# A down product moved behind the up product: four engine queues of a fused block reordered

## Chip, core and metric

The kernel runs on one core of a Trainium2 chip. The metric is the time of one execution in microseconds; the median of three runs is taken.

## What is computed

A transformer-like block over `u` of 4 x 2048 x 512 float32 (4 batches of 2048 tokens, 512 channels), in two halves. The first: a modulated layer norm, a sigmoid gate (512 x 512), and a linear scan over the tokens of a batch. The second, which the change is about, is a feed-forward with weights packed in four bits:

```
h = layernorm(x) * (1 + cb) + sb
gate, up = h @ w_gate, h @ w_up            # 512 -> 1408 each
y = (silu(gate) * up) @ w_down             # 1408 -> 512
x = x + gb * y / sqrt(mean(y * y) + eps)
```

## The kernel before

**Tiles and chunks.** The tokens are cut into 16 tiles of 512 (`n` = 0 to 15, four to a batch, `j` = n % 4). After a prologue (weights unpacked, first half of the block for tiles 0 to 3) comes one `step` per tile. A step works through the hidden dimension in 11 chunks of 128 (`i` = 0 to 10, `q` = 11 n + i). Each value is split in a high and a low part in TensorE's fp32r type, so a product of gate or up is 12 matmuls of 128 x 512 (`project`, lines 1325 to 1338) and a down product 8 (`down`, 1340 to 1356): four with `H1`, one for each output bank `yps[c_]`, then four with `H2`.

**The chain of a chunk.** Gate product into the single bank `gps`; sigmoid on ScalarE (`chunk_sig`, L700); gate times sigmoid on VectorE (`chunk_gs`, L1014), which frees `gps`; up product into the single bank `ups`; its product with that on VectorE (`chunk_h`, L1023), which frees `ups`; the high part `H1` on ScalarE (`chunk_h1`, L707), the low part `H2` on GpSimd (`chunk_h2`, L543); the down product; its four banks added to `acc`, three by VectorE (`evict`, L1042), one copied by ScalarE to `part` (`evict`, L723) and added by GpSimd (`add_part`, L528).

**Other work in the same queues.** Between the products stand pieces of the first half for later tiles, given by the tables `MID` and `SLOT`. `with_a` (tiles 0 to 11): layer norm, transposes `xT` and gate of tile n + 4 (chunks 0 to 3); `with_next` (tiles 0 to 10): `norm_rows` (L877 to L890) in chunks 7 and 9. `with_p` (tiles 0 to 14): for tile n + 1 the scans on VectorE (`scan`, L959; `scan_tail`, L933) and `scan_mul` on ScalarE (L674) in chunks 4 and 5; the transposes `yT` (L1291) in the slots of chunks 6, 7, 8; after each one `add_x` (L975, L983) and, once GpSimd has given the reciprocal deviation (`rstd_p`), `norm_p` (L998) into `yo`; then the transposes `hT2` (L1299), which read all four rows of `yo`:

```python
MID = {9: [("hT2", 0), ("hT2", 1)]}
SLOT = {..., 6: [("yT", 0), ("yT", 1)], 7: [("yT", 2)], 8: [("yT", 3)],
        9: [("hT2", 2), ("hT2", 3)]}
```

The first product of the next tile needs what comes out of `hT2` (`split_x`, L693, L1006).

**The order.** It is written out by hand for each engine; each engine works strictly through its own list and waits on semaphores that count finished instructions. A chunk 2 to 9 on TensorE is gate(i), down(i - 1), MID pieces, up(i), SLOT pieces. DMAs of the steps are all issued by SyncE, in a list of its own, which the change doesn't touch.

Of the kernel before, what the change touches and what calls it, by code (L numbers as in the profile page):

```python
# [15 lines left out]
def adaln_block_kernel(nc, u, a, b, c, d, gate_w, gate_b, d_lr_u, d_lr_v,  # L16
# [26 lines left out]
    NCH = HID // P  # L43
# [13 lines left out]
    with ExitStack() as ctx:  # L57
# [428 lines left out]
        def _(pool):  # L486
# [24 lines left out]
            def rstd_p(r, s):  # L511
                rstd(mvP, rsP, s, "p_mv", "p_eps", "p_rstd", 4 * r + s)
# [24 lines left out]
            def chunk_h2(n, i):  # L537

                q = NCH * n + i
                pool.wait_ge(S_["h1_ok"], q + 1)  # L540
                if q >= 2:
                    pool.wait_ge(S_["d_mm"], 4 * (q - 1))
                nc.gpsimd.tensor_tensor(H2[:, q % 2, :], S[:, q % 2, :], H1[:, q % 2, :].bitcast(F32),  # L543
                                        ALU.subtract).then_inc(S_["h2_ok"], 1)
# [24 lines left out]
            def step(n, with_a, with_p, with_next):  # L569
                for i in range(NCH):  # L570
                    if i == 0 and n:
                        add_part(n - 1, NCH - 1)
                    if i == 1 and n:
                        for s in range(NSUB):
                            final(n - 1, s)
                        for s in range(NSUB):
                            add_out(n - 1, s)
                    if with_a and i in (2, 3):
                        for e in (2 * i - 4, 2 * i - 3):
                            h_sum(n + TPB, e)  # L580
                    if 2 <= i < NCH - 1:
                        add_part(n, i - 1)
                    chunk_h2(n, i)
                    if i == NCH - 1:
                        add_part(n, NCH - 2)
                    if with_p:
                        for s in {6: (0, 1), 7: (2,), 8: (3,)}.get(i, ()):
                            rstd_p(n + 1, s)
                    if with_next and i in (7, 9):
                        rstd_a(n + TPB + 1, i - 7)  # L590
                        rstd_a(n + TPB + 1, i - 6)

            def h_sum(m, e):

                pool.wait_ge(S_["h2a_ok"], 4 * (m - TPB) + e + 1)
                if e < 2:
                    pool.wait_ge(ug_out[e], 32 * m)
                else:
                    pool.wait_ge(ug_out[e % 2], 32 * m + 16)
                nc.gpsimd.tensor_tensor(ugo[:, e % 2, :], h_hi[:, e, :].bitcast(F32),  # L600
                                        h_lo[:, e, :].bitcast(F32), ALU.add
                                        ).then_inc(S_["hsum_ok"], 1)
# [18 lines left out]
        def _(act):  # L621
# [197 lines left out]
            def step(n, j, with_a, with_p):  # L819
                m, r = n + TPB, n + 1  # L820
                for i in range(NCH):
                    if i == 2:
                        evict(n, 0)
                        if with_a:
                            split_h(m)
                    chunk_sig(n, i)
                    if i == 0 and n:
                        evict(n - 1, NCH - 1)
                    if 2 <= i < NCH - 1:
                        evict(n, i - 1)  # L830
                    if with_p and i == 5:
                        scan_mul(r, 2)
                    if with_p and i == 9:
                        h_evac(r, 0, (j + 1) % TPB)
                        h_evac(r, 1, (j + 1) % TPB)
                    if with_p and i == NCH - 1:
                        for c_ in range(DC):
                            split_x(r, c_, True)
                    chunk_h1(n, i)
                    if i == NCH - 1:  # L840
                        evict(n, NCH - 2)
                    if i == 0 and n:
                        final(n - 1)
                    if with_a and i in (0, 1):
                        x_block(m, 2 * i, j, n)
                        x_block(m, 2 * i + 1, j, n)
                    if with_a and i in (2, 3):
                        for e in (2 * i - 4, 2 * i - 3):
                            gate_sig(m, e)
                    if with_p:  # L850
                        for e in {4: (0, 1), 5: (3,)}.get(i, ()):
                            scan_mul(r, e)
                        if i == 9:
                            h_evac(r, 2, (j + 1) % TPB)
                            h_evac(r, 3, (j + 1) % TPB)
# [9 lines left out]
        def _(dve):  # L865
# [308 lines left out]
            def step(n, j, bt, with_a, with_p, with_next):  # L1174
                m, r = n + TPB, n + 1
                for i in range(NCH):
                    if i == 1 and n:
                        for s in range(NSUB):
                            final(n - 1, s)
                    chunk_gs(n, i)  # L1180
                    if i == 0 and n:
                        evict(n - 1, NCH - 1)
                    if with_a and i == 2:
                        split_h(m)
                    if 2 <= i < NCH - 1:
                        evict(n, i - 1)
                    if with_p and i == 5:
                        scan(r, 2, (j + 1) % TPB)
                    chunk_h(n, i)
                    if i == 1:  # L1190
                        evict(n, 0)
                    if with_a and i in (2, 3):
                        for e in (2 * i - 4, 2 * i - 3):
                            gated(m, e, j)
                    if with_a and i == 3 and j == TPB - 1:
                        u_total(bt + 1, m)
                    if with_a and i == 4 and j == TPB - 1:
                        new_coef(bt + 1)
                    if with_p:
                        if i == 4:  # L1200
                            scan(r, 0, (j + 1) % TPB)
                            scan(r, 1, (j + 1) % TPB)
                            scan_tail(r, 0)
                        if i == 5:
                            scan_tail(r, 1)
                            scan(r, 3, (j + 1) % TPB)
                            scan_tail(r, 2)
                            scan_tail(r, 3)
                        if i == 6:
                            add_x(r, 0)  # L1210
                            add_x(r, 1, after=0)
                            norm_p(r, 0, after=1)
                        if i == 7:
                            add_x(r, 2)
                            norm_p(r, 1, after=2)
                        if i == 8:
                            add_x(r, 3)
                            norm_p(r, 2, after=3)
                            norm_p(r, 3)
                    if with_next and i in (7, 9):  # L1220
                        norm_rows(m + 1, (i - 7) // 2)
                if with_p:
                    for c_ in range(DC):
                        split_x(r, c_)
                evict(n, NCH - 2)
# [10 lines left out]
        def _(pe):  # L1236
# [222 lines left out]
            def step(bk, n, j, bt, with_a, with_p):  # L1459
                for i in range(NCH):  # L1460
                    q = NCH * n + i
                    pe.wait_ge(S_["gs_ok"], START + q)
                    project(gps, P * i, n, i == 0, "g_mm")
                    if i == 0 and n:
                        down(n - 1, NCH - 1)
                    if 2 <= i < NCH - 1:
                        down(n, i - 1)
                    for p in MID.get(i, []):
                        if wanted(p, j, with_a, with_p):
                            piece(bk, p, n, bt)  # L1470
                    pe.wait_ge(S_["h_ok"], START + q)
                    project(ups, HID + P * i, n, i == 0, "u_mm")
                    for p in SLOT.get(i, []):
                        if wanted(p, j, with_a, with_p):
                            piece(bk, p, n, bt)
                    if i == 0 and n:
                        out_T(n - 1)
                    if i == 1:
                        down(n, 0)
                    if i == NCH - 1:  # L1480
                        down(n, NCH - 2)
# [31 lines left out]
```

## Time and profile before

| | |
|---|---|
| runs | 1795.35, 1795.88, 1796.42 us |
| median | 1795.88 us |
| profiled execution | 1797.23 us, span 1795.4 us |
| mean granted clock of TensorE | 0.981 of full speed |
| TensorE busy | 1667.7 us (93%), 7616 matmuls |
| VectorE busy | 1213.1 us (68%) |
| ScalarE busy | 650.7 us (36%) |
| GpSimd busy | 766.3 us (43%) |

The span is from the first to the last instruction. Busy time of TensorE is the union of matmuls with modelled ends; successive starts tell more than lengths. In the views an instruction stands with its line, its output and inputs, and in brackets the idle time of its engine before it with what ended it. `y_ps` are the banks of the down product, `bank` those of the pieces, `silu_up` is `S`, `h` is `H1` or `H2`, `y_out` is `yo`.

### The profile page before, as it was taken

What the parts mean: (1) busy time and instruction counts of PE and PEld (TensorE: products, weight loads), DVE (VectorE), ACT (ScalarE), POOL (GpSimd) and SP (SyncE); (2) the same over time, 40 slices, a digit from 0 to 9 for tenths busy, and PEclk for the clock granted to TensorE, in tenths of its full rate; (3) what the DMA queues carried; (4) which work ended last, traced back from release to release, by engine and by line L of the source; (5) the groups of instructions that cost most, each with busy time, mean ns of one, the idle gap of its engine ahead of it and who ended that gap; (6) DMA issues with size and microseconds to landing.
All of it is one profiled execution on the core that took longest, in us unless ns stands there. A gap on an engine that the chain in (4) does not pass through costs nothing. (4 is left out here: it accounts for less than half of the span.)

```text
span 1795.4 us, 22679 instructions
## 1 busy us (share of the span) xinstructions
PE 1667.7 (93%) x7616; PEld 1317.5 (73%) x7616; DVE 1213.1 (68%) x1948; ACT 650.7 (36%) x1163; POOL 766.3 (43%) x870
## 2 busy tenths in 40 slices
PE   6874899999999999999999999999999999999997
PEld 2332677778787777878777787877778787888885
DVE  3665576775867677586767768686776767676754
ACT  3442434334342423434242333424333333333332
POOL 1330435345453444535353454535344343434344
PEclk8987899999999999999999999999999999999999
DMA  7413021212203121210212131031212121111110
GB/s 200 149 69 112 24 90 63 83 59 93 72 36 101 59 83 60 101 64 36 100 53 82 60 111 59 36 100 54 88 54 83 59 65 59 59 60 59 60 48 24
DMA packets 78266, 131.33 MB, mean 73 GB/s; under 512 B 15667, under 2 KB 16190, under 8 KB 78150
## 3 DMA queue, kind: packets, MB, share of 16 engines
q1 hardware_dynamic: 78150, 129.88, 22.3%
q8 instruction: 61, 1.00, 0.2%
q14 instruction: 55, 0.45, 0.1%
HBM read 79.51 MB, written 50.34 MB: 72 GB/s over the span
## 5 line engine op out<-in xcount | busy, mean ns | idle before, releaser
L543 POOL TENSOR_TENSOR h<-silu_up,h 128x512 fp32r<-128x512 f32 x176 | 233.6, 1327 | 429.8 <-ACT h L707 429.8
L1331 PE MATMUL gate_ps<-ffn_x,gu_w 128*128 128x512 f32 x1408 | 358.7, 397 | 16.3 <-DVE silu_up L1014 14.6
L1331 PE MATMUL up_ps<-ffn_x,gu_w 128*128 128x512 f32 x1408 | 349.8, 390 | 0.0
L1042 DVE SCALAR_TENSOR_TENSOR y_acc<-y_ps,dn_scale,y_acc 128x512 f32<-128x512 f32 x480 | 329.7, 743 | 7.7 <-PE y_ps L1355 7.7
L528 POOL TENSOR_TENSOR y_acc<-y_part,y_acc 128x512 f32<-128x512 f32 x160 | 211.5, 1322 | 288.2 <-ACT y_part L723 288.2
L1331 PEld LDWEIGHTS gate_ps<-ffn_x,gu_w 128*128 128x128 f32 x1408 | 258.9, 189 | 70.9 <-DVE silu_up L1014 17.6
L1331 PEld LDWEIGHTS up_ps<-ffn_x,gu_w 128*128 128x128 f32 x1408 | 263.2, 188 | 54.7
L707 ACT ACTIVATE h<-silu_up 128x512 fp32r<-128x512 f32 x176 | 111.0, 631 | 490.7 <-DVE silu_up L1023 489.3
L1014 DVE SCALAR_TENSOR_TENSOR silu_up<-gate_ps,silu_up 128x512 f32<-128x512 f32 x176 | 120.6, 685 | 146.8 <-ACT silu_up L700 146.7
L1351 PE MATMUL y_ps<-h,dn_w 128*128 128x512 f32 x704 | 199.9, 401 | 19.8 <-ACT h L707 17.0
L1023 DVE SCALAR_TENSOR_TENSOR silu_up<-up_ps,silu_up 128x512 f32<-128x512 f32 x176 | 121.1, 688 | 113.1 <-PE up_ps L1336 111.4
L1355 PE MATMUL y_ps<-h,dn_w 128*128 128x512 f32 x704 | 192.0, 394 | 4.4 <-POOL h L543 3.8
L1336 PE MATMUL gate_ps<-ffn_x,gu_w 128*128 128x512 f32 x704 | 188.8, 390 | 0.0
L1336 PE MATMUL up_ps<-ffn_x,gu_w 128*128 128x512 f32 x704 | 188.6, 390 | 0.0
L1351 PEld LDWEIGHTS y_ps<-h,dn_w 128*128 128x128 f32 x704 | 128.0, 188 | 64.0 <-ACT h L707 28.6
L723 ACT ACTIVATE y_part<-y_ps,dn_scale 128x512 f32<-128x512 f32 x160 | 109.8, 686 | 155.5 <-PE y_ps L1355 155.5
L700 ACT ACTIVATE silu_up<-gate_ps 128x512 f32<-128x512 f32 x176 | 104.6, 594 | 162.5 <-PE gate_ps L1336 143.4
L1355 PEld LDWEIGHTS y_ps<-h,dn_w 128*128 128x128 f32 x704 | 130.0, 188 | 42.2 <-POOL h L543 15.7
L1336 PEld LDWEIGHTS gate_ps<-ffn_x,gu_w 128*128 128x128 f32 x704 | 132.5, 188 | 28.6
L1336 PEld LDWEIGHTS up_ps<-ffn_x,gu_w 128*128 128x128 f32 x704 | 132.1, 188 | 27.5
L600 POOL TENSOR_TENSOR ugo<-h_hi,h_lo 128x512 f32<-128x512 f32 x48 | 70.9, 1497 | 85.2 <-DVE h_lo L1050 47.0
L674 ACT ACTIVATE chan<-chan,coef 128x512 f32<-128x512 f32 x64 | 46.3, 724 | 130.2 <-DVE two L959 94.0
(124 smaller groups left out, 2010.2 us busy)
## 6 DMA issues: line engine op xcount, KB each, us to landing
rows<-in_L_attn_u_dram SPq DMA_DIRECT2D x64, 256.0 KB, 5.9
ug_scratch<-ugo SPq DMA_DIRECT2D x64, 256.0 KB, 2.8
chan<-ug_scratch SPq DMA_DIRECT2D x64, 256.0 KB, 4.3
xb<-in_L_attn_u_dram SPq DMA_DIRECT2D x64, 256.0 KB, 4.2
xnew_scratch<-xb SPq DMA_DIRECT2D x64, 256.0 KB, 2.9
xb<-xnew_scratch SPq DMA_DIRECT2D x32, 256.0 KB, 2.7
two<-xnew_scratch SPq DMA_DIRECT2D x32, 256.0 KB, 3.2
out_dram<-xb SPq DMA_DIRECT2D x32, 256.0 KB, 2.0
```

The lines of the kernel that those rows point to most:

```text
L528: nc.gpsimd.tensor_tensor(acc[:, 3, :], part[:, t % 2, :], acc[:, 3, :], ALU.add).then_inc(S_["acc_p"], 1)
L543: nc.gpsimd.tensor_tensor(H2[:, q % 2, :], S[:, q % 2, :], H1[:, q % 2, :].bitcast(F32), ALU.subtract).then_inc(S_["h2_ok"], 1)
L700: nc.scalar.activation(S[:, q % 2, :], gps[:, :], ACT.Sigmoid, scale=SHIFT_UP).then_inc(S_["sig_ok"], 1)
L707: nc.scalar.activation(H1[:, q % 2, :], S[:, q % 2, :], ACT.Copy).then_inc(S_["h1_ok"], 1)
L723: nc.scalar.activation(part[:, t % 2, :], yps[3][:, :], ACT.Copy, scale=dscale[:, 3, i:i + 1]).then_inc(S_["acc_a"], 1)
L1014: nc.vector.scalar_tensor_tensor(out=s_, in0=gps[:, :], scalar=SHIFT_UP, in1=s_, op0=ALU.mult, op1=ALU.mult).then_inc(S_["gs_ok"], 1)
L1023: nc.vector.scalar_tensor_tensor(out=s_, in0=ups[:, :], scalar=SHIFT_UP, in1=s_, op0=ALU.mult, op1=ALU.mult).then_inc(S_["h_ok"], 1)
L1042: nc.vector.scalar_tensor_tensor(out=acc[:, c_, :], in0=yps[c_][:, :], scalar=dscale[:, c_, i:i + 1], in1=acc[:, c_, :], op0=ALU.mult, op1 ...
L1331: nc.tensor.matmul(dst[:, :], w[:, k, col:col + P], X1[:, k, :], start=(k == 0 and w is W1), stop=False)
L1336: ins = nc.tensor.matmul(dst[:, :], W1[:, k, col:col + P], X2[:, k, :], start=False, stop=(k == DC - 1))
L1351: nc.tensor.matmul(yps[c_][:, :], V[:, i, P * c_:P * (c_ + 1)], H1[:, q % 2, :], start=True, stop=False)
L1355: nc.tensor.matmul(yps[c_][:, :], V[:, i, P * c_:P * (c_ + 1)], H2[:, q % 2, :], start=False, stop=True).then_inc(S_["d_mm"], 1)
```

## The change

In chunks 2 to 9 the down product of the preceding chunk is issued behind the up product, still ahead of the SLOT pieces, instead of between gate and up; the MID pieces of chunk 9 now follow the gate product directly. On VectorE the three evictions (and scan 2 in chunk 5) stand behind `chunk_h`; on ScalarE the eviction (and `scan_mul` 2) behind `chunk_h1`; on GpSimd `add_part` behind `chunk_h2`. Semaphores, buffers and counts of instructions stay.

```diff
 # GpSimd, step
+                    chunk_h2(n, i)
                     if 2 <= i < NCH - 1:
                         add_part(n, i - 1)
-                    chunk_h2(n, i)
 # ScalarE, step
                     chunk_sig(n, i)
                     if i == 0 and n:
                         evict(n - 1, NCH - 1)
-                    if 2 <= i < NCH - 1:
-                        evict(n, i - 1)
-                    if with_p and i == 5:
-                        scan_mul(r, 2)
...
                     chunk_h1(n, i)
+                    if 2 <= i < NCH - 1:
+                        evict(n, i - 1)
+                    if with_p and i == 5:
+                        scan_mul(r, 2)
 # VectorE, step
+                    chunk_h(n, i)
                     if 2 <= i < NCH - 1:
                         evict(n, i - 1)
                     if with_p and i == 5:
                         scan(r, 2, (j + 1) % TPB)
-                    chunk_h(n, i)
 # TensorE, step
                     project(gps, P * i, n, i == 0, "g_mm")
                     if i == 0 and n:
                         down(n - 1, NCH - 1)
-                    if 2 <= i < NCH - 1:
-                        down(n, i - 1)
                     for p in MID.get(i, []):
...
                     project(ups, HID + P * i, n, i == 0, "u_mm")
+                    if 2 <= i < NCH - 1:
+                        down(n, i - 1)
                     for p in SLOT.get(i, []):
```

## Rows read from the trace of the kernel before

**Rows 1.** Waits of TensorE between 200 and 1760 us: total, times, longest.

```profile
PE y_ps L1351 <- ACT h L707: 17.0, 26, 1.8
PE gate_ps L1331 <- DVE silu_up L1014: 14.6, 11, 1.5
PE bank L1299 <- DVE y_out L998: 7.0, 11, 0.7
```

**Rows 2.** Timeline of TensorE, tile 4, chunks 4 to 7: start, length, instruction, idle before.

```profile
651.70 1.07 PE L1351 MATMUL y_ps<-h,dn_w 128*128 128x512 f32 x4
...
667.16 1.20 PE L1351 MATMUL y_ps<-h,dn_w 128*128 128x512 f32 x4 [0.79 <-ACT h L707]
...
669.57 2.01 PE L1331 MATMUL up_ps<-ffn_x,gu_w 128*128 128x512 f32 x8
...
672.33 1.04 PE L1291 MATMUL bank<-ident,chan 128*128 128x128 f32 x8
...
675.97 1.07 PE L1351 MATMUL y_ps<-h,dn_w 128*128 128x512 f32 x4
...
677.78 1.98 PE L1331 MATMUL up_ps<-ffn_x,gu_w 128*128 128x512 f32 x8
```

**Rows 3.** Timeline of VectorE, tile 4, chunks 4 to 6.

```profile
653.14 2.06 DVE L1042 SCALAR_TENSOR_TENSOR y_acc<-y_ps,dn_scale,y_acc 128x512 f32<-128x512 f32 x3
...
656.44 0.69 DVE L1023 SCALAR_TENSOR_TENSOR silu_up<-up_ps,silu_up 128x512 f32<-128x512 f32 x1 [1.24 <-PE up_ps L1336]
657.04 1.28 DVE L959 TENSOR_TENSOR_SCAN two<-vecs,carry,chan 128x512 f32<-128x512 f32 x1
...
658.53 1.96 DVE L959 TENSOR_TENSOR_SCAN two<-vecs,carry,chan 128x512 f32<-128x512 f32 x1
...
667.19 2.36 DVE L959 TENSOR_TENSOR_SCAN two<-vecs,carry,chan 128x512 f32<-128x512 f32 x1
...
671.08 0.69 DVE L1014 SCALAR_TENSOR_TENSOR silu_up<-gate_ps,silu_up 128x512 f32<-128x512 f32 x1
```

**Rows 4.** Timeline of GpSimd, tile 4, chunks 4, 5, 8.

```profile
657.87 1.54 POOL L543 TENSOR_TENSOR h<-silu_up,h 128x512 fp32r<-128x512 f32 x1 [2.10 <-ACT h L707]
...
667.18 1.29 POOL L543 TENSOR_TENSOR h<-silu_up,h 128x512 fp32r<-128x512 f32 x1 [3.50 <-ACT h L707]
...
687.90 1.27 POOL L528 TENSOR_TENSOR y_acc<-y_part,y_acc 128x512 f32<-128x512 f32 x1
...
693.37 1.29 POOL L543 TENSOR_TENSOR h<-silu_up,h 128x512 fp32r<-128x512 f32 x1 [4.20 <-ACT h L707]
```

**Rows 5.** Timeline of VectorE, tile 4, chunks 7 and 8.

```profile
686.40 0.55 DVE L890 TENSOR_SCALAR rows<-rows,mvA,rsA 128x512 f32<-128x512 f32 x1 [1.00 <-POOL rsA L505]
...
687.97 1.49 DVE L890 TENSOR_SCALAR rows<-rows,mvA,rsA 128x512 f32<-128x512 f32 x1 [0.93 <-POOL rsA L505]
...
694.10 1.05 DVE L998 TENSOR_SCALAR y_out<-xb,mvP,rsP 128x512 f32<-128x512 f32 x1
...
696.10 0.72 DVE L998 TENSOR_SCALAR y_out<-xb,mvP,rsP 128x512 f32<-128x512 f32 x1 [0.96 <-POOL rsP L505]
```

**Rows 6.** Timeline of TensorE, tile 4, chunks 9 and 10.

```profile
690.11 2.11 PE L1331 MATMUL gate_ps<-ffn_x,gu_w 128*128 128x512 f32 x8 [1.26 <-DVE silu_up L1014]
...
693.35 1.20 PE L1351 MATMUL y_ps<-h,dn_w 128*128 128x512 f32 x4 [0.22 <-ACT h L707]
...
696.88 0.77 PE L1299 MATMUL bank<-ident,y_out 128*128 128x128 f32 x5 [0.63 <-DVE y_out L998]
...
697.40 2.08 PE L1331 MATMUL up_ps<-ffn_x,gu_w 128*128 128x512 f32 x8
...
701.02 2.07 PE L1331 MATMUL gate_ps<-ffn_x,gu_w 128*128 128x512 f32 x8
```

**Rows 7.** Timeline of VectorE and of TensorE, tile 12, chunks 8 and 9.

```profile
1508.36 0.76 DVE L998 TENSOR_SCALAR y_out<-xb,mvP,rsP 128x512 f32<-128x512 f32 x1 [0.96 <-POOL rsP L505]
...
1509.00 1.03 PE L1299 MATMUL bank<-ident,y_out 128*128 128x128 f32 x8
```

## The prediction

> **What bounds the kernel now.** The page's busy table comes first: TensorE is busy for most of the span, VectorE for two thirds of it, so a wait of TensorE is what can be won, and VectorE's queue is the first suspect for what sets one. The waits of TensorE come next [rows 1]: outside the prologue it loses 17.0 us waiting for `h1` ahead of a down product, 14.6 us for the gate bank ahead of a gate product, and 7.0 us for `y_out` ahead of the transposes `hT2`. The longest wait is 1.8 us; nothing is lost ahead of `up`. Then the timelines of one tile (n = 4, of the 16), read by differences of starts, since a start is measured and an end is modelled. A product advances 1.81 us for eight matmuls (675.97 to 677.78), so 0.227 each and 2.72 for gate or up [rows 2]. The waits stand at two places of a tile. In chunk 6 the down product starts 0.79 us late [rows 2], and against the cadence its two passes lose about 1.5 us: 667.16 to 669.57 is 2.41 instead of 1.81, and the start is late by 0.95 (the idle 0.79, plus a modelled end that lies 0.16 behind the cadence). In chunk 9 gate, down and `hT2` all wait [rows 6].
>
> The reader is to see who sets these waits: VectorE's queue. From scan 0 in chunk 4 (657.04) to `norm_p(3)` in chunk 9 (696.10) it is nearly never idle [rows 3, 5]. The down products wait in chunks 6 and 9 because `chunk_h` stands in that queue behind evictions and scans. They are symptoms of a late queue, and taking the wait away moves TensorE only as far as the next thing that the same queue delivers: `chan` for `yT` in chunk 6, the gate bank in chunk 9, and `y_out` for `hT2` in the middle of chunk 9.
>
> **The change part by part.** No instruction, DMA or byte is added or removed; four queues are reordered. All 8 matmuls of a down product move behind the 12 of up; VectorE's three evictions and scan 2 move behind `chunk_h`; ScalarE's eviction and `scan_mul` 2 behind `chunk_h1`; GpSimd's `add_part` behind `chunk_h2`. SP's queue keeps its order; its loads of `xb` hang on `norm_p` and go with it, and its other waits have ended long before they are needed. I follow tile 4.
>
> *Chunks 1 to 4.* `split_h` stays where it was, and TensorE had no wait there. TensorE's total of a chunk is unchanged, so gate 5 starts when it did. But eviction 3 now waits for the down product that stands behind up: it starts after up's end plus half a product. Before, it stood in the shade of up at 653.14 and scan 0 followed `h` at 657.04 [rows 3]. Now up starts at 651.70, where the down product did [rows 2], and down at 654.42; the first bank is ready at 655.78, after the first pass and one matmul of the second; the three evictions take 1.98 back to back, and scan 0 starts at 657.76: **0.72 late**.
>
> *Scans against GpSimd.* A scan that starts while GpSimd runs `h2` or `add_part` is stretched: 1.96 us for scan 1 and 2.36 for scan 3, against 1.28 for scan 0 [rows 3], and each ends 1.28 after GpSimd's instruction has all but ended [rows 4]. `h2` follows `h` by 1.43 (656.44 to 657.87), and `h(4)` can now run at 654.65, right behind up; so `h2(4)` fills GpSimd from 656.08 to 657.37, `add_part(3)` follows at 657.40, and scan 0 meets that, plus 0.73; scan 1 meets nothing, minus 0.68. So the tail of scan 0 and the gate's eviction in chunk 5 come 0.77 late. In chunk 5, `h2` and `add_part(4)` come back to back and the tail of scan 1 meets the second, plus 0.8, while scan 3 meets none, minus 1.08. VectorE's eviction of gate 6 comes **0.45 late**, at 671.53 instead of 671.08.
> The Trainium skill, "SBUF — State Buffer", section "Who interferes with whom", says that the pair of ports which VectorE and GpSimd share is an exclusive lock for a whole instruction, and that issue order decides who blocks. By this rule scan 0 waits for all of `add_part`, 0.2 us more than I take; the rows above show the block released 0.2 ahead of the recorded end.
>
> *Chunk 6.* The down product's wait is gone: 1.5 us. TensorE then reaches `yT` at 667.16 - 0.95 + 2.72 + 1.81 = 670.74, but the last tail ends at 671.6. `yT` starts at 671.66 instead of 672.33 [rows 2]: of 1.5 us saved **0.67** is left.
>
> *Chunks 7 and 8.* VectorE's sum from gate 6 to gate 8 is the same work, 0.45 late. It loses two collisions: `norm_a` of half tile 0 took 1.49 at 687.97 [rows 5] because `add_part(7)` ran at 687.90 [rows 4]; that one now stands behind `h2(8)`, which cannot start before the gate bank's eviction, so it takes the 0.55 of the one at 686.40, minus 0.94. A smaller overlap of a `norm_p` in chunk 7 goes too; I take 0.16. Together 0.45 - 0.94 - 0.16 = -0.65: gate 9, which waits for that eviction (690.11, rows 6), starts 0.65 earlier.
>
> *Chunk 9, where the change decides.* The four `norm_p` rows release the middle pair of `hT2`. `norm_p(2)` took 1.05 at 694.10 beside `h2(8)` at 693.37 [rows 4, 5]; now `h2(8)` is over by then, minus 0.28. So `norm_p(3)` ends 0.93 earlier, and up 9, at 697.40 [rows 6], starts at 696.47. But what filled the wait is gone: before, the down product of chunk 8 ran between gate 9 and `hT2` (from 693.35), and TensorE then lost only 0.63 more. Now it idles from the second transpose, about 692.5, to 695.9, and the down product's 1.81 us comes after up 9. Gate 10, at 701.02 [rows 6], starts at 701.02 - 0.93 + 1.81 = 701.90. **The tile loses 0.88**, and 0.06 more since VectorE's later end in chunk 10 delays the evictions that the next tile's first down product waits for: 0.94.
>
> *Other tiles.* Tiles 3 and 7 end a batch (waits up to 1.8, rows 1); their scan 0 stands behind `new_coef` and comes no later, so up 9 gains some 0.45 more: plus 0.5 each. Tiles 12 to 14 prepare a next tile but no further one, and had no wait in chunk 9: `hT2` ran at 1509.00, right behind the down product [rows 7]. There `yT` 3 comes earlier too, but the add of `x` that follows it stands behind eviction 7, which has moved behind down 7, so only the 0.3 of a collision is won and `norm_p(3)`, at 1508.36 [rows 7], ends near 1508.70. Up 9 gains 0.51 and the down product costs 1.81: **plus 1.3** each. Tile 11 combines both, 1.1. Tile 15 has no pieces and no wait: 0.
>
> Sum: 9 x 0.94 + 2 x 0.5 + 1.1 + 3 x 1.3 = 14.5 us. The profiled execution took 1797.2 us, its span 1795.4, the median of the runs is 1795.9; all terms are differences within the span, so I add them to the median: **1810.4**.
>
> **The rivals.**
> - *The waits are simply gone* (faster). Down's waits for `h1` and `h2` fall (17.0 us in rows 1, and some 4 for the second pass) and nothing takes their place: about 1775. It decides if `norm_p(3)` ends before the third transpose of `hT2` is due, that is 3.5 us earlier than I forecast. For it speaks that these are real idle rows and that up has none; against it that all that `hT2` needs is in the queue that sets the wait. Chance 0.07.
> - *The collisions vanish* (faster, slightly). If scans and tails never meet GpSimd in the new order, 0.73 + 0.8 a tile goes: the nine tiles come to about -0.6, the batch ends to -0.6, the last four, which TensorE's work holds, to +0.5: -4.6 in all, 1791. Half of it gives no change, 1797 to 1801. Against: `add_part` follows `h2` at once and both fall behind `chunk_h`, where the scans stand. Chance 0.11, half of it faster.
> - *More collisions* (slower than forecast). Scan 2 or 3 is met too, plus 0.7 a tile over 12 tiles: 1819 to 1824. Chance 0.12.
> - *Forecast*, 0.70: slower by about 14.5, 1804 to 1816 if no rival holds.
>
> The bounds of the unknown: the collision of scan 0 is between 0 and 1.29, that of the tail likewise; they are taken near the stretches of rows 3. Errors of 0.5 a tile on 15 tiles are 8 us. Range 1801 to 1821, which leaves out the first rival, most of the second and the end of the third. Within 0.2% (3.6 us) is no change for this kernel. Faster 0.12, same 0.07, slower 0.81.
>
> **What the changed profile would show.** (1) The wait of `y_ps` for `h1` outside chunk 0 gone, likewise for `h2`. (2) A new wait of `yT` for VectorE's `chan` in chunk 6, about 0.7 to 0.9. (3) The wait of `hT2` for `y_out` up from 7 us to some 50 in all, 3 or more at each of tiles 0 to 11 and 1.5 to 2 at tiles 12 to 14. (4) Gate 9 waiting still, as before. (5) `norm_a` in chunk 7 at 0.55 instead of 1.49. (6) Tile to tile about 0.9 longer. I am wrong if `hT2` does not wait, or if scans 0 to 3 come out much faster or slower beside GpSimd than here.

## The result and the profile after

The changed kernel takes 1840.3 us in the median of four runs (1838.0 to 1843.9) beside 1795.6 for the kernel before: a ratio of 1.0252, 95% interval 1.0232 to 1.0272, 44.7 us slower. The forecast was 1810.4 with a range to 1821: the sign was right, the size a third of what came. The profiled execution took 1838.8 us, its span 1837.0 against 1795.4. Of all executions behind the numbers of this document one is left out: it took 2637.6 us at a mean granted clock of 0.60, with VectorE's order of before.

TensorE's waits between 200 and 1800 us: who waited for whom, total, times, longest.

```profile
PE bank L1299 <- DVE y_out L998: 40.7, 30, 2.1
PE bank L1291 <- DVE chan L933: 16.7, 15, 1.7
PE gate_ps L1331 <- DVE silu_up L1014: 15.8, 11, 1.7
PE y_ps L1351 <- DVE y_acc L1042: 2.4, 15, 0.2
```

Against [rows 1]: the 17.0 us for `h1` are gone, 16.7 for `chan` stand in their place in chunk 6, gate 9 waits as before, and `hT2` waits 40.7 instead of 7.0. In outline that is the picture that was forecast (it had some 50 for `hT2`, and 0.7 to 0.9 a tile for `chan` where 1.1 came). But these four lines sum to 75.6 us where the waits of before, with some 6 us on the down product that [rows 1] leave out, sum to 44.8: 31 more, and the kernel lost 42 within the span. The rest shows in TensorE's timeline of tile 4, chunks 6 to 10 (gate 0 of this tile starts 10.8 us later than before; gate 4, at 660.06, 11.08 later than at 648.98).

```profile
682.96 1.06 PE L1291 MATMUL bank<-ident,chan 128*128 128x128 f32 x8 [0.98 <-DVE chan L933]
...
700.90 2.11 PE L1331 MATMUL gate_ps<-ffn_x,gu_w 128*128 128x512 f32 x8 [1.41 <-DVE silu_up L1014]
702.85 1.07 PE L1336 MATMUL gate_ps<-ffn_x,gu_w 128*128 128x512 f32 x4
703.76 0.38 PE L1299 MATMUL bank<-ident,y_out 128*128 128x128 f32 x2
705.87 0.33 PE L1299 MATMUL bank<-ident,y_out 128*128 128x128 f32 x1 [1.73 <-DVE y_out L998]
707.56 1.18 PE L1299 MATMUL bank<-ident,y_out 128*128 128x128 f32 x5 [1.37 <-DVE y_out L998]
708.40 3.37 PE L1331 MATMUL up_ps<-ffn_x,gu_w 128*128 128x512 f32 x8
711.60 1.09 PE L1336 MATMUL up_ps<-ffn_x,gu_w 128*128 128x512 f32 x4
712.52 1.09 PE L1351 MATMUL y_ps<-h,dn_w 128*128 128x512 f32 x4
...
715.16 2.09 PE L1331 MATMUL gate_ps<-ffn_x,gu_w 128*128 128x512 f32 x8
```

Gate, two transposes, then 3.4 us in which TensorE runs one transpose, and behind that eight matmuls of up 9 with a length of 3.37 us where [rows 6] have 2.08. The same in three windows: from the first transpose to up 9, these eight matmuls, and the down product with the last transposes. Each line has the window and its length, the busy time of TensorE, its weight load, VectorE, ScalarE and GpSimd with the number of instructions, then the granted clock as a share of full speed, and last the DMA share and GB/s.

```profile
703.76:708.40 4.64, 1.55 (x10) 1.12 (x8) 3.13 (x6) 1.01 (x2) 1.89 (x3) 0.93 0.36 113
708.40:711.60 3.20, 3.20 (x10) 2.54 (x9) 0.00 (x0) 1.15 (x2) 0.00 (x0) 0.57 0.74 245
712.52:715.16 2.64, 2.64 (x17) 2.25 (x16) 1.97 (x3) 1.22 (x3) 1.00 (x1) 1.00 0.00 0
```

The granted clock is 0.57 over those eight matmuls: most of that stretch ran at 1.2 GHz, and the engine is back at 2.4 GHz in the next window. This happens in 9 of tiles 0 to 10, to a different depth: from 3 to some 10 of the twelve matmuls of up 9 are slow. Tiles 1 and 7 have the same waits and stay at full clock.

VectorE in chunks 5, 7 and 8 of the same tile:

```profile
673.52 0.69 DVE L1014 SCALAR_TENSOR_TENSOR silu_up<-gate_ps,silu_up 128x512 f32<-128x512 f32 x1 [0.41 <-ACT silu_up L700]
674.33 0.69 DVE L1023 SCALAR_TENSOR_TENSOR silu_up<-up_ps,silu_up 128x512 f32<-128x512 f32 x1
...
699.70 0.55 DVE L890 TENSOR_SCALAR rows<-rows,mvA,rsA 128x512 f32<-128x512 f32 x1 [0.93 <-POOL rsA L505]
700.16 0.68 DVE L1014 SCALAR_TENSOR_TENSOR silu_up<-gate_ps,silu_up 128x512 f32<-128x512 f32 x1
700.96 0.69 DVE L1023 SCALAR_TENSOR_TENSOR silu_up<-up_ps,silu_up 128x512 f32<-128x512 f32 x1
...
703.54 0.68 DVE L975 TENSOR_TENSOR xb<-bank,xb 128x512 f32<-128x512 f32 x1
704.26 0.69 DVE L983 BATCH_NORM_STATS2 stat<-xb 128x6 f32<-128x512 f32 x1
705.09 0.72 DVE L998 TENSOR_SCALAR y_out<-xb,mvP,rsP 128x512 f32<-128x512 f32 x1
...
706.77 0.74 DVE L998 TENSOR_SCALAR y_out<-xb,mvP,rsP 128x512 f32<-128x512 f32 x1 [0.95 <-POOL rsP L505]
```

`norm_a` takes 0.55 where [rows 5] had 1.49, and `norm_p(2)` 0.72 instead of 1.05, as forecast. But `chunk_h` starts 0.80 behind `chunk_gs`; an instruction that doesn't need its result starts 0.60 behind. Minus 11.08, `norm_p(3)` is at 695.69, against 696.10 before and 695.2 forecast.

### The profile page after: what moved, and what is told of

It reads as the page before. It is cut to its first block, busy times and chain, and to the rows that moved or that the text cites. A ratio compares the mean times of both kernels' runs of the same rounds, so it can differ in the third digit from the quotient of the medians.

```text
span 1837.0 us, 22679 instructions
## 1 busy us (share of the span) xinstructions
PE 1680.9 (92%) x7616; PEld 1337.7 (73%) x7616; DVE 1189.6 (65%) x1948; ACT 650.5 (35%) x1163; POOL 775.5 (42%) x870
## 4 chain that ended last, share of the span: by engine, by line
PE 63%; DVE 25%; issue 4%; POOL 3%; ACT 2%; SPq 1%; DMA 1%; DVEq 0%; POOLq 0%; ACTq 0%
PE up_ps L1331 14%; PE gate_ps L1331 10%; DVE y_acc L1042 7%; PE up_ps L1336 7%; PE y_ps L1355 6%; PE y_ps L1351 6%; PE gate_ps L1336 5%; PE bank L1269 5%; DVE two L959 4%; DVE chan L933 2%; PE bank L1274 2%; DVE ffn_x L1006 2%; PE y_ps L1308 1%; DVE silu_up L1014 1%; PE bank L1260 1%
## 5 line engine op out<-in xcount | busy, mean ns | idle before, releaser
L1331 PE MATMUL up_ps<-ffn_x,gu_w 128*128 128x512 f32 x1408 | 362.7, 401 | 0.0
L1331 PEld LDWEIGHTS up_ps<-ffn_x,gu_w 128*128 128x128 f32 x1408 | 272.4, 195 | 57.0
L528 POOL TENSOR_TENSOR y_acc<-y_part,y_acc 128x512 f32<-128x512 f32 x160 | 223.3, 1396 | 33.3 <-ACT y_part L723 33.3
L1351 PE MATMUL y_ps<-h,dn_w 128*128 128x512 f32 x704 | 198.0, 396 | 3.9 <-DVE y_acc L1042 2.8
L1336 PE MATMUL up_ps<-ffn_x,gu_w 128*128 128x512 f32 x704 | 191.4, 394 | 0.0
L1355 PE MATMUL y_ps<-h,dn_w 128*128 128x512 f32 x704 | 188.7, 390 | 0.0
L1351 PEld LDWEIGHTS y_ps<-h,dn_w 128*128 128x128 f32 x704 | 130.2, 188 | 40.5 <-DVE y_acc L1042 13.7
L1336 PEld LDWEIGHTS up_ps<-ffn_x,gu_w 128*128 128x128 f32 x704 | 134.9, 192 | 28.8
L1355 PEld LDWEIGHTS y_ps<-h,dn_w 128*128 128x128 f32 x704 | 132.1, 188 | 28.0
L1299 PE MATMUL bank<-ident,y_out 128*128 128x128 f32 x256 | 46.9, 312 | 54.3 <-DVE y_out L998 47.9
```

Source lines behind the costliest of these rows:

```text
L528: nc.gpsimd.tensor_tensor(acc[:, 3, :], part[:, t % 2, :], acc[:, 3, :], ALU.add).then_inc(S_["acc_p"], 1)
L1331: nc.tensor.matmul(dst[:, :], w[:, k, col:col + P], X1[:, k, :], start=(k == 0 and w is W1), stop=False)
L1336: ins = nc.tensor.matmul(dst[:, :], W1[:, k, col:col + P], X2[:, k, :], start=False, stop=(k == DC - 1))
L1351: nc.tensor.matmul(yps[c_][:, :], V[:, i, P * c_:P * (c_ + 1)], H1[:, q % 2, :], start=True, stop=False)
L1355: nc.tensor.matmul(yps[c_][:, :], V[:, i, P * c_:P * (c_ + 1)], H2[:, q % 2, :], start=False, stop=True).then_inc(S_["d_mm"], 1)
```

## The experiments

Each is compared with runs of the kernel before on the same chip. Tile times run from the first gate matmul of a tile to that of the next.

**Down 8 back in its place**: the change in chunks 2 to 8 only, on all four engines.

```diff
 # TensorE; the other three likewise
+                    if 2 <= i < NCH - 1 and not (2 <= i < 9):
+                        down(n, i - 1)
                     for p in MID.get(i, []):
...
-                    if 2 <= i < NCH - 1:
+                    if 2 <= i < 9:
                         down(n, i - 1)
```

> The change is kept in chunks 2 to 8 and undone in chunk 9 on all four engines, so that down 8 stands again between gate 9 and the middle transposes. Theory A (the loss is down 8 standing behind the wait of hT2, and the clock that falls in that wait): both go, the small gain in chunks 6 to 9 stays, 1788 to 1794 us, and no matmul of up 9 takes 0.43 us. Rival B (the reordered queues of chunks 4 to 8 are what loses, by VectorE coming later and meeting GpSimd): still above 1805.

Measured: 1816.0 us, ratio 1.0112 (1.0097 to 1.0127). The number is rival B's (above 1805), not theory A's: 24 us of the loss go, 20 stay. Where it stays is seen in chunk 9, with VectorE, GpSimd and TensorE around the last `norm_p` in tile 4:

```profile
700.26 1.65 DVE L1004 TENSOR_SCALAR y_out<-xb,mvP,rsP 128x512 f32<-128x512 f32 x1 [0.96 <-POOL rsP L505]
```

```profile
700.20 1.26 POOL L528 TENSOR_TENSOR y_acc<-y_part,y_acc 128x512 f32<-128x512 f32 x1
```

```profile
701.97 1.11 PE L1309 MATMUL bank<-ident,y_out 128*128 128x128 f32 x5 [2.28 <-DVE y_out L1004]
702.73 3.43 PE L1341 MATMUL up_ps<-ffn_x,gu_w 128*128 128x512 f32 x8
```

Since the queue now arrives earlier, `add_part(8)` starts just ahead of `norm_p(3)`, which takes 1.65 instead of 0.72; the wait is 2.3 us, and the clock falls behind it here too, in nine of tiles 0 to 10. So this number alone doesn't clear the order of chunks 2 to 8; the run *Held back* below does.

**Down 8 alone**: chunk 9 changed, chunks 2 to 8 as before (`if i == 9:` in place of `if 2 <= i < 9:`).

> The reverse: the order of before in chunks 2 to 8, the change in chunk 9 alone. Theory A: up 9 starts when it did before, the down product adds 1.8 us a tile for 15 tiles (27 us), and the clock's fall adds 10 to 20 in tiles 0 to 10: 1833 to 1845 us. Rival B: 1796 to 1810.

Measured: 1845.4 us, ratio 1.0269 (1.0247 to 1.0291), at the upper end of theory A. Moving one down product of eight costs as much as the whole change, within the intervals. The clock falls again in the wait of `hT2`.

**The idle stretch filled**: the changed kernel, and in chunk 9 of tiles 0 to 14, ahead of the middle transposes:

```diff
+                    if i == 9 and with_p:
+                        pe.wait_ge(S_["h_ok"], START + q)
+                        for k in range(12):
+                            nc.tensor.matmul(ups[:, :], W1[:, k % DC, 0:P], X1[:, k % DC, :],
+                                             start=(k == 0), stop=(k == 12 - 1))
```

> The changed kernel with 12 matmuls more per tile (tiles 0 to 14) ahead of the middle transposes of chunk 9, into the up bank once it is free; their result is overwritten by up 9. They fill 2.7 us of the wait for y_out with work that nothing needs. Theory A (some 20 us of the loss is the granted clock at half after that idle stretch): the clock stays at full, all matmuls of up 9 start 0.227 apart, 1818 to 1827 us in spite of 180 added matmuls. Rival C (the loss is the length of the waits and of the added product alone): 1840 to 1845, the filler being hidden or costing up to 1 us at tiles 11 to 14.

Measured: 1821.1 us, ratio 1.0137 (1.0122 to 1.0152): 180 matmuls for nothing (12 in each of 15 tiles) make the changed kernel 19 us faster. TensorE, tile 4:

```profile
696.55 2.89 PE L1481 MATMUL up_ps<-ffn_x,gu_w 128*128 128x512 f32 x12
699.28 0.49 PE L1309 MATMUL bank<-ident,y_out 128*128 128x128 f32 x3
700.38 0.77 PE L1309 MATMUL bank<-ident,y_out 128*128 128x128 f32 x5 [0.61 <-DVE y_out L1004]
700.90 2.08 PE L1341 MATMUL up_ps<-ffn_x,gu_w 128*128 128x512 f32 x8
```

The transposes are held by the same instruction of VectorE as without the filler, and up 9 starts as late, 7.22 us behind gate 9 instead of 7.50, the difference being the slow transposes. But its eight matmuls now take 2.08, and tile 4 lasts 105.1 us against 106.8 in the changed kernel and 103.5 before. Over tiles 0 to 10 the changed kernel is 35.9 us longer than before, this one 16.3. So the clock is 19.6 us. Tiles 1 and 7, which kept their clock in the changed kernel, last as long there as here (105.5 and 106.4), so the filler changes nothing else in tiles 0 to 10; in tiles 11 to 14 it costs 2.8 us together.

**A short filler**: the same with `range(5)`.

> The changed kernel with 5 filler matmuls per tile instead of 12. Theory A (the clock falls in the idle stretch ahead of up 9 of tiles 0 to 10): a wait of 2.6 us is left there; if the fall needs the whole 3.5 us, time as with 12, and 2 to 3 us less since tiles 11 to 14 pay no surplus, 1815 to 1820; if it falls in the shorter wait too, 1830 to 1842. Rival C (filler works otherwise than by the clock): no relation to the granted clock in the rows.

Measured: 1826.3 us, ratio 1.0172 (1.0158 to 1.0186), between the two cases. With some 2.3 us of the wait left the clock still falls, in four of tiles 0 to 10, and stays up in the other seven. So no sharp length of wait can be read here.

**Down 8 alone, with the filler of 12**:

> The change in chunk 9 alone (1845 us) with the 12 filler matmuls in the wait ahead of the middle transposes. Theory A: what is left is the down product itself, 1.8 us in each of tiles 0 to 14, and the filler's surplus at tiles 11 to 14: 1822 to 1828 us, with no matmul of the fp32r products at half clock. Rival: the filler is worth nothing or costs, 1843 to 1850.

Measured: 1830.4 us, ratio 1.0185 (1.0170 to 1.0201), somewhat over the forecast. `up 9` runs at full clock in all tiles, and tiles 4 to 6 last 105.5 us, 2.0 more than before: the bare down product, 1.81, and little else. But the clock falls in chunk 6 of tiles 3 and 11, at the old wait for `h1` of 1.8 us, behind which it had stayed up in the kernel before; they last 3.3 and 4.6 us longer.

**VectorE's order of before in chunks 5 to 8**, everything else as changed:

```diff
+                    if 2 <= i < NCH - 1 and not ((2 <= i < 5 or i == 9)):
+                        evict(n, i - 1)
...
                     chunk_h(n, i)
-                    if 2 <= i < NCH - 1:
+                    if (2 <= i < 5 or i == 9):
                         evict(n, i - 1)
```

Scan 2 of chunk 5 goes ahead of `chunk_h` likewise.

> The changed kernel with VectorE's order of before in chunks 5 to 8 (evictions between the two multiplications of a chunk), the other three engines as changed. Theory D (chunk_h right behind chunk_gs waits for its result, 0.80 us from start to start instead of 0.60, four times in the stretch where VectorE sets the pace): norm_p(3) comes 0.6 to 0.8 us earlier a tile, 1825 to 1833 us. Rival: the 0.2 is hidden in VectorE's idle gaps and norm_p(3) comes when it did, 1838 to 1842.

Measured: 1885.8 us (median of three), ratio 1.0500 (1.0482 to 1.0517), far outside both. TensorE and VectorE of tile 5:

```profile
797.80 2.12 PE L1341 MATMUL up_ps<-ffn_x,gu_w 128*128 128x512 f32 x8 [0.80 <-DVE silu_up L1029]
...
822.31 2.96 PE L1341 MATMUL gate_ps<-ffn_x,gu_w 128*128 128x512 f32 x8 [2.46 <-DVE silu_up L1020]
```

```profile
829.14 0.72 DVE L1004 TENSOR_SCALAR y_out<-xb,mvP,rsP 128x512 f32<-128x512 f32 x1 [1.82 <-POOL rsP L505]
```

The later `chunk_h` stalls up 6, and sends GpSimd's `h2` and `add_part`, one behind the other, into the stretch of the norms, where they hold `norm_p` and then the small `rstd` that the next `norm_p` waits for: 1.82 us instead of 0.95. The clock falls behind these waits in every one of tiles 0 to 14. The 0.2 it was to show is buried.

**One eviction between the two multiplications**, chunks 5 to 8:

```diff
+                    split = with_p and 5 <= i < 9
+                    if split:
+                        evict(n, i - 1, (0,))
                     chunk_h(n, i)
                     if 2 <= i < NCH - 1:
-                        evict(n, i - 1)
+                        evict(n, i - 1, (1, 2) if split else range(3))
```

> The changed kernel with the first of the three evictions put between chunk_gs and chunk_h in chunks 5 to 8. Theory D (chunk_h right behind chunk_gs costs 0.2 us each): the two multiplications stand 1.27 us apart with the eviction between them, the sum of the three is 0.2 shorter, gate 9 starts some 0.6 earlier against its tile, 1828 to 1836 us, unless GpSimd's pair of instructions, 0.45 later, then meets norm_p. Rival: no change, 1838 to 1842, or slower by such a collision.

Measured: 1849.0 us, ratio 1.0303 (1.0282 to 1.0323): slower, the collision named there. VectorE in chunk 8 of tile 4:

```profile
704.35 0.68 DVE L1014 SCALAR_TENSOR_TENSOR silu_up<-gate_ps,silu_up 128x512 f32<-128x512 f32 x1
704.95 0.74 DVE L1042 SCALAR_TENSOR_TENSOR y_acc<-y_ps,dn_scale,y_acc 128x512 f32<-128x512 f32 x1
705.61 0.68 DVE L1023 SCALAR_TENSOR_TENSOR silu_up<-up_ps,silu_up 128x512 f32<-128x512 f32 x1
...
707.52 0.68 DVE L975 TENSOR_TENSOR xb<-bank,xb 128x512 f32<-128x512 f32 x1
...
709.07 0.95 DVE L998 TENSOR_SCALAR y_out<-xb,mvP,rsP 128x512 f32<-128x512 f32 x1
```

From `chunk_gs` to `add_x` it is 3.17 us here and 3.38 in the changed kernel (700.16 to 703.54): the 0.2 is real. But `norm_p` is stretched to 0.95 by `add_part`, which comes later. Most of the 9 us beyond the changed kernel lies in tiles 11 to 14, where the clock now falls behind the wait of `hT2` too.

**VectorE's new order alone**, chunks 6 to 8, on the kernel before.

> The kernel before with VectorE's new order alone, in chunks 6 to 8: chunk_h right behind chunk_gs, the three evictions behind it; the other three engines as before. Theory D: the second multiplication starts 0.80 instead of 0.60 us after the first, and VectorE's way from chunk_gs to add_x grows from 3.17 to 3.37 us in each of chunks 6 to 8; down 8 no longer waits for h1 (0.35 us); as h2 comes earlier norm_p(2) is not stretched (0.3 us back). Net 0 to 0.4 us a tile in tiles 0 to 10: 1795 to 1801 us. Rival: no such growth, norm_p(3) comes 0.3 earlier, 1790 to 1794.

Measured: 1837.6 us, ratio 1.0244 (1.0229 to 1.0258): a miss by 37 us. TensorE still runs down ahead of up, so VectorE, told to take `chunk_h` first, idles 0.73 and 0.99 us in chunks 6 and 7 for the end of up, and gate 9 waits 2.92 us (tile 4; VectorE, then TensorE):

```profile
692.28 0.69 DVE L1023 SCALAR_TENSOR_TENSOR silu_up<-up_ps,silu_up 128x512 f32<-128x512 f32 x1 [0.99 <-PE up_ps L1338]
...
702.59 0.68 DVE L1014 SCALAR_TENSOR_TENSOR silu_up<-gate_ps,silu_up 128x512 f32<-128x512 f32 x1
703.38 0.69 DVE L1023 SCALAR_TENSOR_TENSOR silu_up<-up_ps,silu_up 128x512 f32<-128x512 f32 x1
```

```profile
703.33 3.63 PE L1333 MATMUL gate_ps<-ffn_x,gu_w 128*128 128x512 f32 x8 [2.92 <-DVE silu_up L1014]
```

I had read "VectorE is late there, so up is done" off the changed kernel, where up is done earlier. In chunk 8, where up was done, the 0.79 is seen again.

**GpSimd's order kept in chunk 9**: as with down 8 back, but `add_part(8)` behind `h2(9)`.

> As the kernel with down 8 back in its place (1816 us), but GpSimd keeps the changed order in chunk 9, so that add_part(8) stands behind h2(9) and cannot run beside norm_p(3), which it stretched from 0.72 to 1.65 us there. Theory A2 (what kept that kernel slow is this collision and the clock's fall that the longer wait brings): norm_p(3) back at 0.72, the wait of hT2 near 1.6 instead of 2.5 us, no matmul of up 9 at half clock, 1787 to 1796 us. Rival B (the queues of chunks 4 to 8 lose): 1805 or more.

Measured: 1844.1 us, ratio 1.0272 (1.0254 to 1.0291). The number is again rival B's, 48 us above theory A2, though chunk 9 does what was expected: `hT2` waits 1.35 us (2.28 above) and up 9 is at full clock. But `add_part(8)` now delays the `rstd` of `norm_a` (a gap of 2.69 on VectorE instead of 1.44); `split_x` comes late and meets GpSimd's next pair, and the next tile's gate 0 waits for it:

```profile
PE gate_ps L1344 <- DVE ffn_x L1010: 23.1, 22, 1.2
```

The clock falls there instead, in tiles 1 to 10.

**Held back**, an order between those two: down 8 back in its place, GpSimd waits for `norm_p(3)` and then runs `add_part(8)` ahead of `h2(9)`.

```diff
+                    if 2 <= i < NCH - 1 and not (2 <= i < 9):
+                        if with_p:
+                            pool.wait_ge(S_["p_norm"], 4 * (n + 1) + 4)
+                        add_part(n, i - 1)
                     chunk_h2(n, i)
```

> As the kernel with down 8 back in its place (1816 us), but GpSimd waits for norm_p(3) before add_part(8), still ahead of h2(9): it meets neither norm_p(3) nor, as when it stood behind h2(9), norm_a of chunk 9. Theory: the wait of hT2 falls from 2.5 to 1.6 us, up 9 runs at full clock, and gate 0 of the next tile has no new wait: 0.4 us a tile faster than before, 1787 to 1795 us. Rival (the reordered chunks 4 to 8 lose by themselves): 1800 or more.

Measured: 1790.6 us, ratio 0.9965 (0.9951 to 0.9979), faster than before. `hT2` waits 15.2 us in all, and no matmul of up 9 is slow. With the change in seven of its eight chunks and this one wait added the kernel wins, and tiles 4 to 6 last 0.4 us less than before; the order of chunks 2 to 8 is not what loses.

**The kernel before with one late `add_part`**: `add_part(7)` of chunk 8 behind `rstd_p` and a wait for `norm_p(3)`.

> The kernel before with one edit on GpSimd: add_part(7) leaves its place ahead of h2(8) and waits for norm_p(3). Theory E (in VectorE's paced stretch a GpSimd instruction beside norm_a or norm_p costs TensorE its whole length): norm_a of chunk 7 takes 0.55 instead of 1.49, gate 9 starts 0.9 earlier and so does up 9, 1784 to 1790 us. Rival: the 0.94 is taken back by another wait, 1793 to 1797.

Measured: 1785.5 us against 1794.8 on this chip, ratio 0.9953 (0.9936 to 0.9971). The wait of gate 9 falls from 14.6 [rows 1] to

```profile
PE gate_ps L1335 <- DVE silu_up L1018: 4.6, 11, 0.6
```

while the 17.0 us for `h1` stand as they were. The wait that the change removes was worth less than one that it left.

**That, and the change in chunk 6 alone**, where the 1.5 us stood.

> The kernel before with the late add_part(7) (1785.5 us) and with the change in chunk 6 alone, where the down product's wait for h1 and h2 stood. Theory (VectorE's queue paces tiles 0 to 10, TensorE tiles 12 to 14): the gain of chunk 6 is taken back by the wait of gate 9 in tiles 0 to 10, and only tiles 11 to 14 keep up to 1 us each: 1779 to 1787 us. Rival (removing TensorE's wait in chunk 6 is worth its 1.5 us in each of 15 tiles): 1760 to 1768.

Measured: 1785.8 us, ratio 0.9936 (0.9924 to 0.9949), the same as without it within the intervals. Tiles 12 to 14 gain 0.7 us each (86.7 against 87.4), tiles 1 to 10 lose 0.2.

## Why the prediction was wrong

- **What bounds the kernel** (VectorE's queue sets TensorE's waits): right. Two runs that leave the waits for `h1` alone or remove them differ by nothing, and one edit to what VectorE meets takes 10 us off TensorE's waits and some 9 off the time.
- **Scans against GpSimd**: right within 0.1. Scan 0 starts at 668.82 - 11.08 = 657.74 (657.76 forecast), is stretched to 1.94, scans 1 to 3 take 1.28, and the tail of scan 1 takes 1.52 (VectorE and GpSimd, tile 4):

```profile
668.38 1.29 POOL L528 TENSOR_TENSOR y_acc<-y_part,y_acc 128x512 f32<-128x512 f32 x1
668.82 1.94 DVE L959 TENSOR_TENSOR_SCAN two<-vecs,carry,chan 128x512 f32<-128x512 f32 x1
...
676.91 1.28 DVE L959 TENSOR_TENSOR_SCAN two<-vecs,carry,chan 128x512 f32<-128x512 f32 x1
677.02 2.26 POOL L528 TENSOR_TENSOR y_acc<-y_part,y_acc 128x512 f32<-128x512 f32 x1
678.30 1.52 DVE L933 SCALAR_TENSOR_TENSOR chan<-two,coef,chan 128x512 f32<-128x512 f32 x1
```

 The stretch goes both ways: `add_part`, 0.11 behind scan 2, takes 2.26 instead of 1.29. The Trainium skill, "SBUF — State Buffer", section "Who interferes with whom", says that a VectorE instruction contends with GpSimd when it has two inputs in SBUF or runs in a two-port mode, and not with at most one SBUF input otherwise. The trace agrees: scans and tails, with two inputs in SBUF, are stretched, and evictions, with one, are not (0.73 to 0.76 throughout). The block again ended 0.2 before the recorded end.
- **Chunk 6**: `yT` at 682.96 - 11.08 = 671.88 against 671.66 forecast; 0.45 won instead of 0.67. The forecast's terms for VectorE here (0.77 + 0.8 - 1.08) sum to 0.49, not to the 0.45 that it carried on; the trace has the eviction of gate 6 0.57 late (682.73 - 11.08 against 671.08).
- **Chunks 7 and 8: a term was missing.** "The same work" was not the same sum: with `chunk_h` right behind `chunk_gs` the wait for its own result (`gs_ok`, line 1022) shows, 0.80 instead of 0.60, four times. Gate 9 came 0.29 earlier instead of 0.65, and up 9, freed of its slow transposes, some 0.4 instead of 0.93. At full clock the tile loses 1.6 (the filler run), not 0.94. The row was there: in chunk 10 of the kernel before, the two already stand side by side, 706.07 and 706.86. The loss of 1.6 is the 2.0 of down 8 alone at full clock less the 0.4 that *Held back* won.
 The Trainium skill, "VectorE: DVE Perf Modes", section "The DRAIN you can't avoid", holds from chained copies that a semaphore after each costs nothing extra. Here a multiplication that waits on the one before it is 0.2 us behind one that doesn't; the measurement decides.
- **Chunk 9: the failed step.** That TensorE "idles from the second transpose, about 692.5, to 695.9" was right as a length (3.4 us, 0.6 later) and priced as time alone: the sum had no term for the clock. The down product had kept TensorE at work in the middle of that wait. Without it the engine is granted 1.2 GHz for part or most of up 9 behind the wait, in 9 of 11 tiles: 19.6 us over tiles 0 to 10.
 The Trainium skill, "TensorE: Matmul & The Clock Gate", section "What's actually happening", says that the clock follows how busy the engine has been; the trace agrees in tile 4, 0.57 granted behind the wait and 1.00 from 712.52 on. It leaves open why tiles 1 and 7 were spared.
- **Other tiles**: 12 to 14 lose 1.6 to 1.7 each (1.3 forecast), 11 loses 1.3 (1.1), 3 and 7 some 0.9 at full clock (0.5), 15 nothing.

The sum within the span: 14.5 forecast, 19.6 for the clock, 8.0 for what the forecast was short by at full clock, mainly the spacing and what it delays (16.3 - 9.5 in tiles 0 to 10, 6.2 - 5.0 in the last five), 42.1 together; the spans differ by 41.6. The rivals with a faster outcome failed where it was said that they must: `norm_p(3)` is not 3.5 us earlier, and GpSimd is met. The range was too narrow since its bounds came from collisions alone; nothing in it stood for the clock, though the page of the kernel before shows slices below full clock in the prologue, where TensorE idles. That the sign came out right is no luck, the down product's cost was seen; the size was missed by the term left out.

## What to carry to other kernels

A wait of the bounding engine is worth only the distance to the next thing that the same late queue delivers; work that stands inside another wait is free where it is and costs its whole length, and here the clock on top, when it is moved out of it. When an order is turned round, read the start-to-start distance of each new pair of neighbours from a place where they already stand together. And where one engine's instructions stretch another's, shift the one that is not needed soon, with a wait on the very instruction it disturbs: that gave 9 us here, where the reordering with down 8 left in place and such a wait gave 6.

## What the runs showed of the hardware

- Filling an idle stretch of TensorE with 12 useless matmuls a tile made the kernel 19 us faster. Behind equal waits (tiles 1 and 4 of the changed kernel, 1.4 and then 1.7 and 1.4 us) the clock fell in one and not in the other, and behind a wait of 1.8 us in chunk 6 of tile 3 it fell in one run and not in the kernel before. Why it spares some was not settled.
- VectorE's tensor-scalar instruction on 128 x 512 takes 0.55 to 0.77 us alone and up to 1.65 beside GpSimd's tensor-tensor instruction; batch statistics (0.69) and evictions (0.73 to 0.76), which have one of their two inputs in PSUM, kept their time.
- Four engines' orders go together: either half of a matched pair alone (VectorE's new order with the old TensorE order in chunks 6 to 8, or the reverse in chunks 5 to 8) was 42 and 89 us slower than the kernel before, beside 45 for the change in all four.
